# Flamingo block with routed experts: the gather for block b + 8 is issued ahead of the scatter-add of block b

**Profiler page.** How to read it: one execution, slowest core, us unless ns; L and a number is a source line. 1 busy time by engine, 2 the same in 40 slices (tenths; PEclk the granted TensorE clock), 3 DMA queues, 4 the chain that set the end, 5 groups by cost and what they waited for, 6 DMA issues and landing times. The chain is left out here.

```text
span 1531.1 us, 26865 instructions
## 1 busy us (share of the span) xinstructions
PE 1301.7 (85%) x7520; PEld 915.9 (60%) x7521; DVE 961.5 (63%) x1870; ACT 714.1 (47%) x1280; POOL 532.5 (35%) x460
## 2 busy tenths in 40 slices
PE   4997999999999999679998446998988889998960
PEld 4785444444444444257776345877777778887850
DVE  5874677777777777266554597655555555655632
ACT  3332377777777777522222011444444444555520
POOL 2332212122122122021212102665666666666740
PEclk9998599999999999879999678999999999999995
DMA  6778778879899887353331113788788888888878
GB/s 193 203 206 216 193 207 209 226 203 220 225 210 220 226 208 188 116 176 111 114 120 49 48 55 114 169 193 195 174 185 187 191 192 182 186 207 186 173 106 329
DMA packets 177163, 272.09 MB, mean 178 GB/s; under 512 B 38048, under 2 KB 105632, under 8 KB 168896
## 3 DMA queue, kind: packets, MB, share of 16 engines
q1 hardware_dynamic: 142112, 184.70, 43.3%
q0 software_dynamic: 32672, 82.33, 25.9%
q10 hardware_dynamic: 2304, 4.20, 0.7%
HBM read 160.79 MB, written 109.84 MB: 177 GB/s over the span
## 5 line engine op out<-in xcount | busy, mean ns | idle before, releaser
L673 DVE TENSOR_REDUCE a_tops<-a_top_ps 128x1 f32<-128x512 f32 x512 | 329.5, 685 | 128.0 <-PE a_top_ps L734 128.0
L627 ACT ACTIVATE a_probs<-a_logit_ps 128x1024 f32<-128x1024 f32 x256 | 257.5, 1024 | 70.3 <-PE a_logit_ps L744 69.0
L1541 POOL DMA_INDIRECT sums_scr<-e_y,row_sum x128 | 202.4, 1581 | 166.3 <-DMA sums_scr<-e_y,row_sum 90.4
L734 PE MATMUL a_top_ps<-k_op,q_op 48*128 48x512 f32 x512 | 187.2, 520 | 3.5 <-DVE a_tops L673 3.4
L1599 DVE TENSOR_SCALAR e_y<-e_y_ps,xg 128x512 f32<-128x512 f32 x128 | 96.1, 751 | 107.1 <-issue 48.5
L597 POOL TENSOR_TENSOR a_less_hi<-a_minus,a_one 4x512 fp32r<-4x512 f32 x32 | 33.0, 1030 | 357.7 <-ACT a_minus L633 357.7
L1623 PE MATMUL e_h_ps<-w_hi,e_xT_lo 128*128 x512 | 151.3, 295 | 4.0 <-DVE e_xT_lo L1586 3.0
L1562 ACT ACTIVATE e_relu<-e_h_ps 128x256 f32<-128x256 f32 x128 | 49.1, 383 | 222.7 <-PE e_h_ps L1625 222.7
L734 PEld LDWEIGHTS a_top_ps<-k_op,q_op 48*128 48x128 f32 x512 | 79.3, 191 | 117.6 <-DVE a_tops L673 78.1
L1624 PE MATMUL e_h_ps<-w_hi,e_xT_hi 128*128 x512 | 148.2, 289 | 0.0
L1625 PE MATMUL e_h_ps<-w_lo,e_xT_hi 128*128 x512 | 148.0, 289 | 0.0
(11 more groups left out here) (304 smaller groups left out, 2562.9 us busy)
## 6 DMA issues: line engine op xcount, KB each, us to landing
wt_scr<-a_w_turned SPq DMA_DIRECT2D x32, 1024.0 KB, 4.3
w_raw<-wt_scr SPq DMA_DIRECT2D x32, 1024.0 KB, 8.8
w_raw<-in_L_ffn_W SPq DMA_DIRECT2D x32, 512.0 KB, 4.9
a_w_raw<-in_L_ffn_W SPq DMA_DIRECT2D x32, 512.0 KB, 5.0
q_op<-qT_scr SPq DMA_DIRECT2D x192, 64.0 KB, 4.4
k_op<-kT_scr SPq DMA_DIRECT2D x192, 64.0 KB, 4.6
sums_scr<-m_zeros POOLq DMA_DIRECT2D x18, 256.0 KB, 2.3
p_x<-in_x SPq DMA_DIRECT2D x4, 1024.0 KB, 11.6
```

Of the source, the lines that this page charges most:

```text
L627: act.activation(probs[s % 2][:, 2 * slot:2 * slot + 2, :].rearrange("p j q -> p (j q)"), logit_ps[slot][:], ACT.Exp, scale=1.0 / math.sqr ...
L673: dve.reduce_max(tops[i][:, head, c:c + 1], top_ps[odd][:], AX.X).then_inc(top_found, 1)
L734: pe.matmul(top_ps[odd][:], q_op[i][rows, pair, c * P:(c + 1) * P], k_op[i][rows, pair, :], start=True, stop=True).then_inc(top_scored, 1)
L1541: pool.indirect_dma_start(out=sums_scr[b % 2], out_offset=bass.IndirectOffsetOnAxis(ap=row_sum[:, b:b + 1], axis=0), in_=y[b % DEEP][:], i ...
```

**Timings so far.**

- median of three runs: 1528.41 us
- the profiled execution's own time: 1532.72 us
- its span: 1531.1 us
- PE busy: 1301.7 us (85%)
- DVE busy: 961.5 us (63%)
- ACT busy: 714.1 us (47%)
- POOL busy: 532.5 us (35%)
- scatter-adds (L1541): 128, mean 1581 ns of GpSimd
- gathers in the loop (L1545): 120, mean 1086 ns of GpSimd
- TensorE busy, 1000 to 1100 us: 88.80 us
- share of the DMA engines, 1000 to 1100 us: 0.83

**Reference program.**

```python
x = x + tanh(g_xattn) * attention(layernorm(x), ctx)          # 4 x 512 tokens of 512
x = x + tanh(g_ffn) * ffn(layernorm(x))

def ffn(hidden):
    xf = hidden.reshape(-1, 512)                              # 2048 tokens
    idx, w = _route(xf, Wr, br)                               # 6 of 32 experts for each token
    gate = zeros((T, 32)).at[arange(T)[:, None], idx].add(w)
    def step(acc, ew):
        w1, w2, g = ew                                        # [256, 512], [512, 256], [T]
        h = square(relu(xf @ w1.T)) @ w2.T
        return acc + g[:, None] * h, None
    acc = scan(step, zeros_like(xf), (W1, W2, gate.T))
    return square(relu(xf @ Ws1.T)) @ Ws2.T + acc
```

**Patch.** In GpSimd's loop over blocks the gather for block b + 8 now stands directly behind the wait for `y_kept` of block b, ahead of the wait on `added` and of the scatter-add of block b. No operation, buffer or semaphore is added or taken away.

```diff
                 for b in range(BLOCKS):
                     pool.wait_ge(y_kept, b + 1)
-                    wait(pool, added[b % 2], 16 * (b // 2))
-                    pool.indirect_dma_start(out=sums_scr[b % 2], out_offset=bass.IndirectOffsetOnAxis(ap=row_sum[:, b:b + 1], axis=0),
-                                            in_=y[b % DEEP][:], in_offset=None, compute_op=ALU.add).then_inc(added[b % 2], 16)
                     n = b + GATHERS
                     if n < BLOCKS:
                         pool.indirect_dma_start(out=xg[b % GATHERS][:], out_offset=None, in_=xn_scr,
                                                 in_offset=bass.IndirectOffsetOnAxis(ap=row_token[:, n:n + 1], axis=0),
                                                 compute_op=ALU.bypass).then_inc(x_in[b % GATHERS], 16)
+                    wait(pool, added[b % 2], 16 * (b // 2))
+                    pool.indirect_dma_start(out=sums_scr[b % 2], out_offset=bass.IndirectOffsetOnAxis(ap=row_sum[:, b:b + 1], axis=0),
+                                            in_=y[b % DEEP][:], in_offset=None, compute_op=ALU.add).then_inc(added[b % 2], 16)
```

**Outcome.** The kernel now needs 1.1% less time.

The changed kernel takes 1512.9 us in the median (1508.97 to 1516.92), the kernel before 1528.71 us: 15.8 us less, ratio 0.989 with a 95% interval of 0.9856 to 0.9925. The profiled execution took 1516.92 us, the longest of the four, with a span of 1515.3 us.

The account below looks back on a forecast made before the run. The prediction took TensorE to set the pace, with 43.2 us of gather waits: four fifths become waits on scatter landings, a fifth, about 9 us, comes off 1528.71 us, giving 1519.5 us, range 1499 to 1532.

Parts of the forecast that it names:

- the direction and the range: Whole kernel: 1519.5 us, range 1499 to 1532; faster by over 0.2% 0.60, within 0.2% 0.27, slower by over 0.2% 0.13.
- TensorE's gather waits are worth only about 9 us of their 43.2: Experts' stretch, TensorE: of 43.2 us of gather waits in 26 places, only a fifth, about 9 us, is gained.
- the gain was put at 9 us: Whole kernel: estimated gain of about 9 us, a fifth of TensorE's 43.2 us of gather waits in the experts' stretch.
- each gather would leave one slot, 3.2 us, earlier: GpSimd's issue stream: issue times stay, the gather's block moves by one slot, so each gather leaves about 3.2 us earlier.
- most of the 43.2 us would go: TensorE in the experts' stretch: gathers 3.2 us earlier exceed the 2.72 us wait, so most of 43.2 us should go.
- four fifths of it would turn into waits for scatter landings: Experts' stretch: scatter-adds leave and land as before, so four fifths of the 43.2 us become waiting on scatter landings.
- TensorE as the pace: Where the change acts, TensorE sets the pace, its work running without a gap except where a token gather has not landed.
- The slower side: Where GpSimd is not behind, each scatter-add leaves 1.3 us later: 30 us at full price, likelier a third, 1538 us; 0.13.

**Why the time fell, and where the prediction was right and wrong.**

**The main cause.** The scatter-add's instruction lost one of its two waits. In the kernel before it waits both for y of its block and for the landing of the scatter-add two blocks back, and GpSimd starts writing its descriptors 0.80 us (median) after that landing. In the changed kernel the gather in front has already waited for y, the scatter-add waits for the landing alone, and it starts 0.27 us after it. With the wait for y put back on the scatter-add in the new order, where it is always fulfilled already, the start went to 0.80 us and the time to 1531.85 us (ratio 1.0006, 0.9977 to 1.0035). With the old order kept and the two waits parted by a one-element memset, the start went to 0.27 us and the time to 1515.09 us (ratio 0.9898, 0.9854 to 0.9941). The change itself gave 1512.9 us against 1528.71 us (0.989, 0.9856 to 0.9925).

**Why half a microsecond counts.** The delay lies in a loop. A scatter-add that starts beside a 1 MB weight load lands after 9.7 us; the one two blocks on starts 0.86 us (mean) after that landing; and 6.5 us later, two scatter-adds and two gathers of GpSimd's time without a stop over 0.35 us, the next one meets the next load. The loads came every 17.07 us. With one wait the three terms are 0.29, 9.80 and 6.42 us, and the loads came every 16.58 us: of the three only the first changed by more than 0.1 us. Over the 24 periods from 1000 to 1440 us that is 11.7 us. The start of the stage up to its sixth load gave 4.7 us more (64.3 to 59.6 us), which is over half a microsecond for each load. With the wait for y put back on the scatter-add it was still short, 60.4 us, so that part is not shown to come from the second wait.

Of this second wait the Trainium skill, Perfetto Trace Analysis, section Identifying Dependency Chains, says that instructions which wait on several engines "may have EventSemaphore instructions inserted prior to the instruction with additional wait conditions". The trace agrees and shows where it stands. In the experts' loop of the kernel before, GpSimd has 126 such instructions of 17 ns, one for each scatter-add that waits for a landing. The changed kernel has 8, for the last blocks, which have no gather in front. With the wait for y put back there are 126, with the waits parted by the memset none. In the gaps, this instruction starts 0.02 us after the landing, and the scatter-add starts 0.76 us after its end; without it the scatter-add starts 0.27 us after the landing. So the half microsecond goes with this instruction and lies behind it, and not in its 17 ns. What happens in that time no row shows.

**Right by luck: the direction and the range.** The prediction gave 1519.5 us (1499 to 1532) and said faster. The time is less and in the range, but by a cause that the prediction does not have, so the hit says nothing for its mechanism. One of its judgements does stand: that TensorE's gather waits are worth only about 9 us of their 43.2. With sixteen gather buffers in the old order they were gone and the time fell by 8.6 us. The change did not remove them, though.

**Wrong in size: the gain was put at 9 us and is 15.8 us.** It was put down as a fifth of TensorE's 43.2 us of gather waits. That was not a mis-sized term but another cause: the two waits stood on the scatter-add in the source, and that they cost 0.5 us after each landing was no term of the sum.

**Wrong: each gather would leave one slot, 3.2 us, earlier.** It was argued that GpSimd's issues keep their times and only the gather's block moves by one. The stream did keep its pattern, but the scatter-add moved: it now leaves 6.3 us after y instead of 2.7, and the gather 4.1 instead of 4.6. A gather is issued 8.6 us ahead of its transposition in both kernels.

**Wrong: most of the 43.2 us would go, and four fifths of it would turn into waits for scatter landings.** TensorE still waits 37.1 us for gathers, and VectorE's waits for landings fell from 43.5 to 25.0 us. With sixteen gather buffers and the old order the gather waits do go, and the time falls only from 1529.22 to 1520.65 us. The prediction named TensorE as the pace; the pace was set by GpSimd's loop of landing, start and next scatter-add. TensorE's gather waits follow it: 43.2 us before, 37.1 us with the change, 49.3 us with the second wait put back and 34.7 us with the waits parted. That they are the place where a late GpSimd reaches TensorE is argued from these four numbers and not shown by a run of its own.

**The slower side was real, but needs another order.** The prediction feared that a gather ahead of each scatter-add would make it later, up to 30 us at full price. In the changed kernel the gather has been issued before the landing comes, so nothing of it lies behind the landing. With the gather put behind the wait and ahead of the scatter-add, the scatter-add starts 2.07 us after the landing and the kernel takes 1558.19 us.

**Ring depth.** Doubling the y buffers in the changed kernel gave 1510.91 us (ratio to the kernel before 0.989, as without them). The Trainium skill, Perfetto Trace Analysis, section Optimization Strategy, reads a gap that repeats on the engine that should be busiest as a possible lack of buffers. Here that does not hold for the y ring. For the gather ring it holds: doubling it gave 8.6 us in the old order (1529.22 to 1520.65 us) and 28.2 us in the new one (1512.9 to 1484.67 us).

**Left open.** With sixteen gather buffers the new order takes 1484.67 us and the old 1520.65 us. The start after a landing differs as with eight (0.27 and 0.79 us), but while weights are loaded the landings waited for also took 8.65 instead of 9.35 us. An estimate from the 27 gaps with one wait, 0.52 us each, is 14 of the 36 us. Whether the rest follows from the one wait was not tried; nor was the old order with its two waits swapped.

**What to carry to other kernels.**

Where an engine stands waiting for a landing, measure landing to start, and compare it across the instructions that wait for one semaphore and for two; a wait that is always fulfilled was not free here. Move the other wait to an earlier instruction of the same engine (here a gather, or a 0.09 us memset), and keep everything else out of the space between the landing and the instruction that it releases. Follow the loop before naming a bottleneck: landing, start, and engine time to the next one, and look whether any of the three has slack. Here none had, while the wait of the busiest engine, TensorE, pointed at the gathers, which this change hardly moved.

**What the runs showed of the hardware.**

- On GpSimd an indirect DMA with two waits starts 0.77 to 0.80 us (medians) after the landing that releases it and one with a single wait 0.27 us after it. The second wait is an instruction of its own of 17 ns ahead of the DMA, 126 of them in the kernel before and 8 in the changed one. Where nothing is waited for, the gap in front of the DMA is 0.30 us with two waits as with one: the second wait costs only where the engine stands.
- In the kernel before, a scatter-add of 128 rows of 2 KB lands after 5.1 us (median) when no weight load is in flight at its start and after 8.8 us when one is. The first one beside each load of 1 MB, the one that GpSimd then waits for, takes 9.7 us (mean), and the load itself 9.3 us (median of 25).
